# A routed-expert stage: who issues the row transfers, and how they are cut

## The edit

All of it but the zero row is in the expert part. Tokens are cut into five lots (four of 512, one of 320), each in groups of 128 partitions (the last of 64). In the route block the sync engine issues loads of z, stores of rows and weights in turn, and the scalar engine issues none and takes the exponential first. In the tile block the scatter of tile k - 2 is issued behind the fetch of tile k + 2. In the gather block each of the five lots has a buffer of its own. Unused slots fetch the last token's row in place of a zero row.

```diff
+LOTS = tuple((at, min(4 * SLOTS, TOKENS - at)) for at in range(0, TOKENS, 4 * SLOTS))
...
# route block, sync engine
+            load_z(0)
+            load_z(1)
             for tile, name in ((below, "below"), (steps_t, "steps"), (codes, "codes"), (spare, "spare")):
                 sp.dma_start(tile[...], t[name]).then_inc(s_const, 16)
-            for e in range(EXPERTS):
-                for tile, dram in ((w_gate, t["w_gate"]), (w_up, t["w_up"]), (w_down, t["w_down"])):
-                    sp.dma_start(tile[:, e, :, :], dram[e]).then_inc(s_w, 16)
+            for c in range(len(LOTS)):
+                load_w(2 * c)
+                if c + 2 < len(LOTS):
+                    sp.wait_ge(s_tr, c + 1)
+                    load_z(c + 2)
+                load_w(2 * c + 1)
+                sp.wait_ge(s_zt, c + 1)
+                store_z(c)
+            for i in range(2 * len(LOTS), 3 * EXPERTS):
+                load_w(i)
+            for c in (len(LOTS) - 2, len(LOTS) - 1):
+                sp.wait_ge(s_zr[c % 2], zr_done(c))
...
# route block, scalar engine
-            load_z(0)
-            load_z(1)
-            rows(0)
-            rows(1)
             act.wait_ge(s_r, HIT_STEPS + 1)
             a(ex[:, :], gap[:, :], ACT.Exp).then_inc(s_ex, 1)
-            for c in range(2, CHUNKS):
+            for c in range(len(LOTS)):
                 rows(c)
-            for i in range(2):
-                act.wait_ge(s_zr[i], CHUNKS // 2 * 16)
...
# tile block, GpSimd
-            for k in range(TILES):
+            for k in range(TILES + 2):
                 if k + 2 < TILES:
                     fetch(k + 2)
-                spread(k)
+                if k > 1:
+                    spread(k - 2)
...
# gather block, sync engine
-            for c in range(CHUNKS):
-                if c >= GOT:
-                    sp.wait_ge(s_mix, c - GOT + 1)
-                sp.dma_start(got[c % GOT][:, :, :, :],
-                             t["y_rows"][2 * c * CT:2 * (c + 1) * CT, :].rearrange("(q p k) d -> p q k d", p=TP, k=2)
-                             ).then_inc(s_got[c % GOT], 16)
+            for c in range(NL):
+                for at, q, n, p in spans(c):
+                    sp.dma_start(got[c][0:p, q:q + n, :, :],
+                                 t["y_rows"][2 * at:2 * (at + n * p), :].rearrange("(q p k) d -> p q k d", p=p, k=2)
+                                 ).then_inc(s_got[c], 16)
```

More of the change, by code:

```diff
@@ L835, in ratio_phase @@
         posb = sb("posb", [DP, DH, SEQ], F32)
-        zero_row = sb("zero_row", [1, D], F32)
         shift = sb("shift", [128, 1], F32)
@@ L914, in ratio_phase @@
         s_zst = [sem(f"s_zst{i}") for i in range(2)]
-        s_clear = sem("s_clear")
         block = ctx.enter_context(nc.Block())
@@ L919, in ratio_phase @@
         N_SET = 1 + 2 * DH + 1 + TAPS * J + J
-        N_ZERO = 4 + 2
+        N_ZERO = 3 + 2
         HD, HP = len(R_DIRECT), len(R_POOLED)
@@ L996, in front @@
                         f_rows(f, g)
-                    sp.wait_ge(s_zero, N_ZERO)
-                    sp.dma_start(t["z_rows"][TOKENS:, :], zero_row[0:1, :]).then_inc(s_clear, 16)
                 def main(self, x, tail, front):
@@ L1015, in last @@
                         sp.wait_ge(done, 16 * (CHUNKS // 2))
-                    sp.wait_ge(s_clear, 16)
             units(Run())
@@ L1023, in _ @@
             g.memset(b.xpad[:, :, :, 0:TAPS - 1], 0.0).then_inc(s_zero, 1)
-            g.memset(zero_row[:, :], 0.0).then_inc(s_zero, 1)
             g.memset(shift[:, :], HALF_LOG_EPS).then_inc(s_zero, 1)
@@ L1674, in route_stage @@
         which = sb("which", [1, TILES], F32)
-        zc = [sb(f"zc{i}", [DP, DH, CT], F32) for i in range(2)]
-        zt = [sb(f"zt{i}", [TP, TG, D], F32) for i in range(2)]
+        zc = [sb(f"zc{i}", [DP, DH, 4 * SLOTS], F32) for i in range(2)]
+        zt = [sb(f"zt{i}", [SLOTS, 4, D], F32) for i in range(2)]
         ps_zt = [pb(f"ps_zt{i}", [128, 2, BANK], F32) for i in range(2)]
@@ L1690, in route_stage @@
         s_zr = [sem(f"s_zr{i}") for i in range(2)]
-        s_hot = sem("s_hot")
         s_map = sem("s_map")
@@ L1694, in route_stage, with lot, zr_done, load_z @@
         PARTS = GROUPS * 2 // PART
+        def lot(c):
+            at, n = LOTS[c]
+            whole = n // SLOTS * SLOTS
+            return [(at, whole, 0, SLOTS)] + ([(at + whole, n - whole, whole // SLOTS, n - whole)] if n > whole else [])
+        def zr_done(c):
+            return sum(16 * len(lot(k)) for k in range(c % 2, c + 1, 2))
         @block.sync
         def _(sp):
+            def load_z(c):
+                at, n = LOTS[c]
+                sp.dma_start(zc[c % 2][:, :, 0:n], t["z_scratch"][:, :, at:at + n]).then_inc(s_zc[c % 2], 16)
+            def store_z(c):
+                for at, n, q, p in lot(c):
+                    sp.dma_start(t["z_rows"][at:at + n, :].rearrange("(q p) d -> p q d", p=p),
+                                 zt[c % 2][0:p, q:q + n // p, :]).then_inc(s_zr[c % 2], 16)
+            def load_w(i):
+                e, k = i // 3, i % 3
+                tile, dram = ((w_gate, t["w_gate"]), (w_up, t["w_up"]), (w_down, t["w_down"]))[k]
+                sp.dma_start(tile[:, e, :, :], dram[e]).then_inc(s_w, 16)
+            load_z(0)
+            load_z(1)
             for tile, name in ((below, "below"), (steps_t, "steps"), (codes, "codes"), (spare, "spare")):
                 sp.dma_start(tile[...], t[name]).then_inc(s_const, 16)
-            for e in range(EXPERTS):
-                for tile, dram in ((w_gate, t["w_gate"]), (w_up, t["w_up"]), (w_down, t["w_down"])):
-                    sp.dma_start(tile[:, e, :, :], dram[e]).then_inc(s_w, 16)
+            for c in range(len(LOTS)):
[10 more added lines that the diff above has]
+                sp.wait_ge(s_zr[c % 2], zr_done(c))
         @block.gpsimd
@@ L1778, in _ @@
             step(v_.tensor_copy(tile_f[:, :], slot_tile[:, :]))
+            assert done[0] == SLOT_STEPS
             code_of = codes[:, :, :].rearrange("p g k -> p (g k)")
@@ L1795, in _ @@
                 step(tt(of[:, :, 0:TILES], of[:, :, 0:TILES], spread(code_of, i, TILES), ALU.mult))
-                tt(is_row[i % 2][:, :, :], spread(row_f, i, SLOTS), steps_b(SLOTS), ALU.is_equal).then_inc(s_hot, 1)
+                tt(is_row[i % 2][:, :, :], spread(row_f, i, SLOTS), steps_b(SLOTS), ALU.is_equal).then_inc(s_r, 1)
+                done[0] += 1
             step(tt(past[:, :, :], steps_t[0:1, 0:TILES].unsqueeze(2).broadcast_to([1, TILES, EXPERTS]),
@@ L1808, in _ @@
             step(v_.tensor_scalar(source[:, :], target[:, :], 1, None, ALU.logical_shift_right))
-            step(v_.tensor_scalar(source[:, :], source[:, :], TOKENS, None, ALU.min))
+            step(v_.tensor_scalar(source[:, :], source[:, :], TOKENS - 1, None, ALU.min))
             step(v_.tensor_copy(weight[:, :], ps_map[:, TILES:2 * TILES]))
@@ L1814, in _ @@
             a = nc.scalar.activation
-            def load_z(c):
-                act.dma_start(zc[c % 2][:, :, :], t["z_scratch"][:, :, c * CT:(c + 1) * CT]).then_inc(s_zc[c % 2], 16)
             def rows(c):
@@ L1821, in rows @@
                 if c > 1:
[L1822 to L1829, removed]
-            load_z(0)
-            load_z(1)
-            rows(0)
-            rows(1)
+                    act.wait_ge(s_zr[c % 2], zr_done(c - 2))
+                n = -(-LOTS[c][1] // SLOTS)
+                for at, w in ((0, min(n, 2)), (2, n - 2)):
+                    m = a(zt[c % 2][:, at:at + w, :].rearrange("p q d -> p (q d)"), ps_zt[c % 2][:, at // 2, 0:w * D], ACT.Copy)
+                m.then_inc(s_zt, 1)
             act.wait_ge(s_r, HIT_STEPS + 1)
             a(ex[:, :], gap[:, :], ACT.Exp).then_inc(s_ex, 1)
-            for c in range(2, CHUNKS):
+            for c in range(len(LOTS)):
                 rows(c)
-            for i in range(2):
-                act.wait_ge(s_zr[i], CHUNKS // 2 * 16)
         @block.tensor
@@ L1849, in rows @@
                     pe.wait_ge(s_zt, c - 1)
-                for q in range(TG):
+                for q in range(-(-LOTS[c][1] // SLOTS)):
+                    n = min(SLOTS, LOTS[c][1] - q * SLOTS)
                     for m_ in range(DH):
                         at = (q % 2) * D + m_ * DP
-                        m = nc.tensor.transpose(ps_zt[c % 2][0:TP, q // 2, at:at + DP], zc[c % 2][:, m_, q * TP:(q + 1) * TP],
+                        m = nc.tensor.transpose(ps_zt[c % 2][0:n, q // 2, at:at + DP], zc[c % 2][:, m_, q * SLOTS:q * SLOTS + n],
                                                 ident[0:DP, 0:DP])
@@ L1857, in place @@
             def place(i):
-                pe.wait_ge(s_hot, i + 1)
+                pe.wait_ge(s_r, SLOT_STEPS + 4 * (i + 1))
                 for n in range(PART):
@@ L1870, in _ @@
             mm(ps_tot[0:TP, 0:GROUPS * EXPERTS], ones[:, :], rhs, start=True, stop=True).then_inc(s_count, 1)
+            rows(1)
             rows(2)
+            place(0)
```

(58 more changed lines are left out.)

## The program it belongs to

```python
h = tokens(x)                                   # 64 images x 37 tokens = 2368 rows of 192
h = h + mamba(_layernorm(h))
h = h + _L0_ffn_ref(_layernorm(h))              # the part that the change touches
h = h + two_direction_mamba(_layernorm(h))
h = h + tree_ffn(_layernorm(h))

def _L0_ffn_ref(x, router_w, Wg, Wu, Wd):       # E = 8 experts, K = 2, H = 768
    logits = xf @ router_w.T
    top_logits, top_idx = jax.lax.top_k(logits, K)
    top_w = jax.nn.softmax(top_logits, axis=-1)
    out = jnp.zeros_like(xf)
    for e in range(E):
        w_e = jnp.sum(top_w * (top_idx == e), axis=-1)
        h = jax.nn.silu(xf @ Wg[e].T) * (xf @ Wu[e].T)
        out = out + h @ Wd[e].T * w_e[:, None]
    return out
```

## Where the time went without the edit

| what | us |
|---|---|
| median of 3 runs (lowest, highest) | 2440.56 (2429.68, 2443.58) |
| the profiled execution | 2447.75 |
| its span in the profile | 2445.9 |
| route block, first issue to last vector step | 747.55 to 849.32 |
| tile block, first fetch to last scatter | 854.07 to 1351.25 |
| TensorE in it, first to last matmul | 856.94 to 1349.55 |
| gather block, first DMA issue to last add | 1360.33 to 1440.70 |

### One profiled run, no edit

One profiled execution on the slowest core, in us unless ns is written; L12 is line 12 of the kernel. 1 busy time (PEld: TensorE's weight loads), 2 busy tenths in 40 slices (PEclk: granted clock), 3 DMA queues, 4 the chain that ended last, 5 costly groups with the idle time before them and its releaser, 6 DMA issues. The chain is left out here.

```text
span 2445.9 us, 22381 instructions
## 1 busy us (share of the span) xinstructions
PE 1814.8 (74%) x6500; PEld 1146.5 (47%) x6501; DVE 1534.2 (63%) x1487; ACT 1160.9 (47%) x2473; POOL 1399.5 (57%) x727
## 2 busy tenths in 40 slices
PE   6676766686662588888878117988889998998876
PEld 4444443454331555555555105555555555555533
DVE  1278877787881422222222123899999899989994
ACT  0488777877770011111111004666566666666640
POOL 0377776778760011111111004999899999989990
PEclk9789887888785598898899556999899999999986
DMA  3212111111207400000000122223122232222211
GB/s 131 95 60 71 51 64 65 70 59 59 84 8 187 111 17 18 18 18 18 16 19 14 39 62 80 81 93 106 72 100 80 85 105 80 80 80 85 106 49 30
DMA packets 49093, 163.02 MB, mean 67 GB/s; under 512 B 7198, under 2 KB 17898, under 8 KB 49034
## 3 DMA queue, kind: packets, MB, share of 16 engines
q1 hardware_dynamic: 40762, 150.02, 18.5%
q0 software_dynamic: 4224, 8.66, 1.2%
q10 hardware_dynamic: 4048, 3.64, 0.5%
HBM read 151.60 MB, written 10.69 MB: 66 GB/s over the span
## 5 line engine op out<-in xcount | busy, mean ns | idle before, releaser
L379 POOL TENSOR_TENSOR c_val<-c_dx,c_rows 128x888 f32<-128x888 f32 x256 | 541.1, 2141 | 3.8 <-POOL c_dx L369 2.7
L451 PE MATMUL c_ps_y<-c_val,ident 128*128 128x444 f32 x1024 | 422.9, 559 | 20.2 <-DVE c_val L761 17.1
L756 DVE TENSOR_TENSOR_SCAN c_dec<-c_dec,c_val 128x888 f32<-128x888 f32 x192 | 385.0, 2005 | 57.2 <-ACT c_dec L678 49.2
L1518 DVE TENSOR_TENSOR_SCAN a_dec<-a_dec,a_val 128x888 f32<-128x888 f32 x128 | 257.5, 2011 | 79.6 <-ACT a_dec L1369 70.0
L451 PEld LDWEIGHTS c_ps_y<-c_val,ident 128*128 128x128 f32 x1024 | 198.9, 198 | 202.2 <-issue 159.8
L1048 POOL TENSOR_TENSOR a_val<-a_dx,a_rows 128x888 f32<-128x888 f32 x128 | 275.1, 2159 | 18.0 <-PE a_ps_y L1111 17.3
L1111 PE MATMUL a_ps_y<-a_val,a_half_id 128*128 128x444 f32 x512 | 246.9, 628 | 49.3 <-DVE a_val L1530 43.1
L1928 POOL DMA_INDIRECT y_rows<-e_y,b_target x44 | 43.5, 988 | 396.7 <-DVE e_y L2051 396.7
L1369 ACT ACTIVATE a_dec<-a_delta,a_m_a 128x288 f32<-128x288 f32 x384 | 172.2, 491 | 126.3 <-DVE a_dec L1448 125.7
L1053 POOL TENSOR_TENSOR a_val<-a_val,a_rows 128x888 f32<-128x888 f32 x80 | 164.9, 2062 | 116.1 <-DVE a_val L1525 115.2
L384 POOL TENSOR_TENSOR c_val<-c_val,c_rows 128x888 f32<-128x888 f32 x64 | 181.2, 2832 | 62.1 <-DVE c_val L756 62.1
(11 more groups left out here) (267 smaller groups left out, 3002.9 us busy)
## 6 DMA issues: line engine op xcount, KB each, us to landing
c_rows<-rows SPq DMA_DIRECT2D x128, 592.0 KB, 5.0
a_rows<-rows SPq DMA_DIRECT2D x64, 592.0 KB, 4.1
a_ratio<-in_x SPq DMA_DIRECT2D x8, 864.0 KB, 4.5
b_w_gate<-in_w_gate SPq DMA_DIRECT2D x8, 576.0 KB, 27.6
b_w_up<-in_w_up SPq DMA_DIRECT2D x8, 576.0 KB, 28.2
b_w_down<-in_w_down SPq DMA_DIRECT2D x8, 576.0 KB, 29.3
g_got<-y_rows SPq DMA_DIRECT2D x8, 444.0 KB
z_scratch<-a_behind_z SPq DMA_DIRECT2D x8, 222.0 KB, 4.3
```

What stands on the lines that cost most here:

```text
L379: g.tensor_tensor(val[n % VALS][:, :, :], dx[x.buf][:, :, :], row(n, 0), ALU.mult).then_inc(s_val, 1)
L451: m = mm(ps_y[:, h, 0:YB], ident[:, :], v[:, h * YB:(h + 1) * YB], start=lead, stop=last)
L756: v_.tensor_tensor_scan(out, d, v, 0.0, ALU.mult, ALU.add).then_inc(s_scan, 1)
L1518: v_.tensor_tensor_scan(d, d, flat(val[n % VALS][:, :, :]), 0.0, ALU.mult, ALU.add).then_inc(s_scan, 1)
```

## A guess before measuring

The prediction took three stretches of the expert part as bound by the late exponential then weights, TensorE's waits for rows, and slow read-back: 2440.6 - 34 - 109 - 58 = 2239, taken as 2237 us, range 2205 to 2275.

## Measured

New time over old: 0.905, so faster.

The changed kernel takes 2206.9 us (median of 4 runs, 2203.78 to 2211.44) against 2441.4 us before (4 runs): a ratio of 0.905, 95% interval 0.9016 to 0.9083. The profiled execution has a span of 2203.6 us against 2445.9 us, 242.3 us less. The medians are over all runs of a kernel, the ratios and intervals over its fast runs alone, so a ratio can differ from the quotient of the two medians.

| part, from and to | before us | after us | difference |
|---|---|---|---|
| up to the first matmul of the tile block | 856.94 | 818.90 | -38.0 |
| from there to the start of the last scaling of a tile's output (the tile block) | 492.65 | 356.04 | -136.6 |
| from there to the first instruction of the next phase | 91.38 | 26.72 | -64.7 |
| the rest | 1004.9 | 1001.9 | -3.0 |

The account below looks back on a forecast made before the run.

Parts of the forecast that it names:

- The three places where time would be saved: Expert part: route block -34 us, tile block -109 us, gather block -58 us, each bound by something else.
- Those waits: Tile block: TensorE waited 89.0 us for fetched rows in 41 waits; fetches issued two tiles ahead save -89 us.
- The term that was mis-sized: the clock: Tile block: an estimated 20 us more saved where fewer gaps between matmuls keep TensorE's clock up.
- The other side: Tile block: unbroken matmuls drop the granted clock to 0.5, tiles take 14 us, kernel 2477 us; chance of slower 0.02.
- Gather block: Read-back: 128 partitions use all sixteen DMA engines; five lots take about 22 us instead of 80, -58 us.
- Route block: Before the tile block: exponential free of DMA issues, map ready near 805, tile start near 823, -34 us.
- a wrong step: Route block: the scalar engine's exponential, 35.19 us behind DMA issues, holds up everything of the map.
- The second half of my reasoning: Route block: weights then set the end, 14 MB taking 59 us plus some 15 us unused bandwidth; tile start near 823.

## Looking back

### Why the prediction was right on the total and wrong in one step and one size

I forecast 2237 us, between 2205 and 2275; it came to 2206.9 us, 30 us below my number and 1.9 us above the lower end of the range, so the total was right by a small margin. The terms add up to 2239.6 us; the last 2.6 us down to 2237 have no reason in the prediction. The three places where time would be saved were right. One of the three was right for a wrong reason, and all three sizes were too small.

**The main cause: the order of fetches and scatters, -137 us of the trace's 242.** In the kernel before, GpSimd issued the fetch for tile k + 3 behind the scatter of tile k, which waits for that tile's finished output, so TensorE waited about 2.2 us for rows in each tile. Those waits, 89.0 us in 41 tiles, I had sized right, and TensorE did become the only bound: the tile block fell from 492.7 to 356.0 us. With that order alone put into the kernel before, the kernel took 2309.9 us against 2451.5, and the block 356.9 us. With it alone taken out of the changed kernel, it took 2345.6 us in place of 2206.9 and the block 493.4.

**The term that was mis-sized: the clock, put at 20 us, measured 48.** The waits explain 89.0 of the block's 136.6 us. The other 47.6 us are matmuls that ran at the lower level (1.2 GHz of 2.4) in about half of the tiles: the granted clock over the block was 0.92 and became 1.00, and four gate matmuls took 2.77 us at the lower level and 1.46 at the upper. With the new order 1444 matmul records keep TensorE busy for 320.0 us, where 1440 kept it busy for 363.9 in the kernel before. That the gaps were the reason is shown by filling them: with the late fetches kept, nine unused matmuls per tile in place of the wait kept the clock at 1.00 and made the kernel 36 us faster by the medians, 2309.4 against 2345.6, and the block 33.6 us shorter. The Trainium skill, page TensorE: Matmul & The Clock Gate, section The HAM clock gate, says that the throttled state is the default and that activity releases it; in the tile block the trace agrees. In the route block of the kernel before, TensorE was busy for 20 of 20 us (820 to 840 us) at a granted clock of 0.50, so there a busy engine was not enough. My 20 us had no working behind them. An estimate from the trace of the kernel before would have been close: a tile without a slow stretch took about 10.2 us there, which less its wait of 2.1 is 8.1, and 44 such tiles take 356 us, which gives this term without any assumption on how many drops remain.

**The other side did not come.** I had named as the strongest rival that unbroken matmuls bring the granted clock down to 0.5, for 2477 us. They did not: over 310 us without a gap it was 1.00.

**Gather block, put at -58 us, measured -64.7.** The reason was right: the read-back was slow because a transfer of 74 partitions uses two of the sixteen DMA engines. It used 0.13 of the DMA engines' time, 9.4 us for one of the eight chunks of tokens. With each read of the kernel before cut into 64 and 10 partitions and nothing else touched, a chunk took 2.4 us and the stretch from the last tile's output to the next phase 35.5 instead of 91.4 us; the kernel took 2389.8 us against 2439.0. The Trainium skill, page DMA: Bandwidth & Descriptors, section on why a DMA increments its semaphore by 16, gives the rule: the engines used are the largest number up to 16 that divides the outermost size of both sides, 2 for 74 and 16 for 64 or 128. The measured share of 0.13, two sixteenths, agrees. The change got to 26.7 us; its lots of 128 partitions also need fewer and larger steps, and no run separates what those 8.8 us came from. The size was off because the five lots took 15.7 us from the first issue to the last add, where I had put 22.

**Route block, put at -34 us, measured -38.0, but by a wrong step.** That this term came close was luck. I wrote that the map hung on the late exponential of the scalar engine, which stood behind DMA issues. With the exponential moved to the front of the scalar engine's work and nothing else, the kernel took 2450.1 us against 2439.0: nothing gained, although it was done 38 us earlier. What held the map was TensorE's queue: the transposes of the fourth of eight chunks of tokens stood ahead of the one-hot matmuls that build the map. The load of that chunk hung 31 us in the scalar engine's queue while the weights, all issued at once, kept the DMA engines full, and the chunk came at 813. With the weights paced as well, the one-hot matmuls started at 769.9 in place of 814.6. The second half of my reasoning stood: once that is gone, the weights end the block, with TensorE waiting 20.5 us for the last of them and starting at 818.9 where I had 823. The weights took about 68 us from their first issue, where I had put 59 and 15. But with only the exponential early and the weights paced, the scalar engine still issuing and rows still in groups of 74, the kernel took 2442.3 us against 2451.5, a gain of 9 us only. Most chunks then waited about 8.5 us for a store, the last weight landed at 837.3, and the last row store, issued at 813.6 beside nine weights, at 841.4. So pacing and an early exponential do not suffice; which of the remaining edits brings the other 29 us stays open.

**The sum.** The four parts are -38.0, -136.6, -64.7 and -3.0 us (outside the three blocks, where I had put nothing; the runs of the kernel before spread over 14 us, so it may be noise). My terms sum to 201 us and the traces to 242.3 (the medians to 234.5); of the 41 us between, 27.6 are the clock, 6.7 the gather block, 4.0 the route block and 3.0 the rest.

### What to carry to other kernels

Where a wait of the busiest engine recurs in each iteration, count both the wait and the slower instructions around it: take the time of an iteration without either and multiply, rather than subtract the waits. In one in-order issuing queue, put a fetch that needs little ahead of a store that needs the iteration's end, as far ahead as the buffers allow. Look at the DMA share of a slow transfer before its bytes: a share near 2/16, in a stretch that waited for nothing else, was here the sign of a partition count (74) that two engines served, and cutting the transfer into 64 and 10 mended it. An engine that finishes early gains nothing if another engine's in-order queue holds something late ahead of the same work.

### What the runs showed of the hardware that I had not expected

Gaps of about 2.2 us per tile (none over 3.0 us) were enough to have the granted clock fall in about half of the tiles, which cost 47.6 us where I had put 20; 387 useless matmuls in those gaps made the kernel 36 us faster by the medians. One DMA issue of the scalar engine took 30.87 us, and the issue behind it 5.02 us, while the sync engine's 14 MB of weights kept the DMA engines full (share 1.03). In the kernel before the scalar engine did no work in that time: its exponential stood 35.19 us behind the issues.
